# Causal attention: later keys of diagonal tiles set to zero by VectorE behind the exponentials, in place of mask products ahead of the scores

## The diff under test

The four mask products ahead of a diagonal step's scores go, and the bias products open the banks instead, as in the other steps. Behind each of the two exponentials of such a step VectorE multiplies the first 128 queries of two heads, in place in SBUF, by a tile of ones and zeros (`keep_key`, with a minimum against 3e38 in the same instruction). The weighing, GpSimd's sum and VectorE's own sum in the last unit wait for these products in diagonal steps. The masks in the row tiles, for the maxima, stay.

```diff
@@ -901,6 +901,7 @@
 NR = len(ROWS)
 assert NR == NS
 LEAD = NR + 2
+MASK_PARTS = 2
 
 HEAD_AT = [0, 2, 1, 3]
 CHUNK_LAST = [max(s for s in range(NS) if STEPS[s][0] == c) for c in range(CQ)]
...
@@ -1002,6 +1003,12 @@
 
 
 EARLIER_SUMS = summed_by(UNITS - 2, NS - 1)
+
+
+def masked_by(u, s):
+
+    diagonal = [kt >= TPB * c for c, kt in STEPS]
+    return sum(diagonal) * u + sum(diagonal[:s + 1])
 
 
 def first_weights(sp, core, wq1, wq2, wk):
...
@@ -1310,41 +1318,34 @@
             def scores(u, s):
                 c, kt = STEPS[s]
                 r, w = divmod(u, 2)
-                off, diagonal = step_width(s), kt >= TPB * c
-                to = []
-                if diagonal:
-                    for j in range(HPT):
-                        if j % 2 == 0:
-                            to.append(take_pair(("score", u, s, j // 2)))
-                        pe.matmul(to[j // 2][:, j % 2, off:off + P], ident_b[:, :], later_key[:, :],
-                                  start=True, stop=True)
+                off = step_width(s)
                 if kt == 0:
                     pe.wait_ge(bias_ready, u * CQ + c + 1)
                 for a in range(2):
-                    if not diagonal:
-                        to.append(take_pair(("score", u, s, a)))
+                    to = take_pair(("score", u, s, a))
                     for j in (2 * a, 2 * a + 1):
                         rows = slice(j * HD, (j + 1) * HD)
-                        pe.matmul(to[a][:, j % 2, off:BLK], ones_b[rows, :],
-                                  bias[u % 2][rows, c * BLK + off:(c + 1) * BLK],
-                                  start=not diagonal, stop=False, skip_group_check=diagonal)
+                        pe.matmul(to[:, j % 2, off:BLK], ones_b[rows, :],
+                                  bias[u % 2][rows, c * BLK + off:(c + 1) * BLK], start=True, stop=False)
                     for j in (2 * a, 2 * a + 1):
-                        last = pe.matmul(to[a][:, j % 2, off:BLK], strip(kT[w][r % 2], j, kt * P, (kt + 1) * P),
-                                         strip(qT[w][r % 2], j, c * BLK + off, (c + 1) * BLK), start=False, stop=True,
-                                         skip_group_check=diagonal)
+                        last = pe.matmul(to[:, j % 2, off:BLK], strip(kT[w][r % 2], j, kt * P, (kt + 1) * P),
+                                         strip(qT[w][r % 2], j, c * BLK + off, (c + 1) * BLK), start=False, stop=True)
                     last.then_inc(scored, 1)
 
             def weigh(u, s):
                 c, kt = STEPS[s]
                 r, w = divmod(u, 2)
                 off = step_width(s)
-                first, final = kt == 0, s == CHUNK_LAST[c]
+                first, final, diagonal = kt == 0, s == CHUNK_LAST[c], kt >= TPB * c
                 if first and u * CQ + c:
                     pe.wait_ge(y_copied, u * CQ + c)
                 if first and c == 0 and w == 0 and r % 2 == 0:
                     pe.wait_ge(fill_copied, FREED_BY_ACT[NTH[("v", r // 2, 3)]])
                 for j in range(HPT):
-                    pe.wait_ge(exped, (u * NS + s) * 2 + j // 2 + 1)
+                    if diagonal:
+                        pe.wait_ge(masked, MASK_PARTS * masked_by(u, s - 1) + min(j // 2 + 1, MASK_PARTS))
+                    else:
+                        pe.wait_ge(exped, (u * NS + s) * 2 + j // 2 + 1)
                     at = kt * 2 * P + r % 2 * P + (w * 2 + j % 2) * HD
                     last = pe.matmul(bank[6][HEAD_AT[j] * HD:(HEAD_AT[j] + 1) * HD, off:BLK],
                                      v_rows[r // 2 % 2][:, at:at + HD], held(u, s)[:, j, off:BLK],
...
@@ -1570,6 +1571,8 @@
                 c, kt = STEPS[s]
                 off, g, n = step_width(s), u * NS + s, summed_by(u, s)
                 pool.wait_ge(exped, 2 * g + 2)
+                if kt >= TPB * c:
+                    pool.wait_ge(masked, MASK_PARTS * masked_by(u, s))
                 if kt == 1:
                     pool.wait_ge(weighed, g)
                 if n > 1:
...
@@ -1620,6 +1623,7 @@
             for i in range(2):
                 v.did(dve.memset(maxima[i][:, :], -3e38))
             dve.wait_ge(pconst, 2)
+            v.did(dve.tensor_scalar(keep_key[:, :], mask[:, :], -1.0, 1.0, ALU.is_ge, ALU.mult))
             v.did(dve.tensor_copy(later_key[:, :], mask[:, :]))
             v.did(dve.tensor_copy(ident_b[:, :], core["ident"][:, :]))
             v.did(dve.tensor_reduce(select[:, :], core["ident"][:, :].rearrange("p (g q) -> p q g", q=QT),
...
@@ -1643,10 +1647,21 @@
                         maxima[u % 2][:, :].rearrange("p (h q c) -> p h q c", h=HPT, q=QT)[:, 2 * a:2 * a + 2, qt, kc],
                         pair_banks(("row", u, n, a))[:, :, 0:width], AX.X, ALU.max).then_inc(row_max, 1)
 
+            def drop_later(u, s):
+
+                off, g = step_width(s), u * NS + s
+                for a in range(2):
+                    dve.wait_ge(exped, 2 * g + a + 1)
+                    own = held(u, s)[:, 2 * a:2 * a + 2, off:off + P]
+                    dve.scalar_tensor_tensor(own, own, 3e38, keep_key[:, :].unsqueeze(1).to_broadcast([P, 2, P]),
+                                             ALU.min, ALU.mult).then_inc(masked, 1)
+
             def share_sum(u, s):
                 c, kt = STEPS[s]
                 off, g, n = step_width(s), u * NS + s, summed_by(u, s) - EARLIER_SUMS
                 dve.wait_ge(exped, 2 * g + 2)
+                if kt >= TPB * c:
+                    dve.wait_ge(masked, MASK_PARTS * masked_by(u, s))
                 if kt == 1:
                     dve.wait_ge(weighed, g)
                 if n > 1:
...
@@ -1767,6 +1782,8 @@
                         early_turn(0, NORM_AT[i + 1, 0])
                     if i == NS - 2 and u + 1 < UNITS:
                         negate(u + 1)
+                    if STEPS[i][1] >= TPB * STEPS[i][0]:
+                        drop_later(u, i)
                     if row_in(u, i):
                         row(*row_in(u, i))
                     for place in range(2):
```

More of the change, by code:

```diff
@@ L1054, in phase_rest @@
         after_part = sb("after_part", 2)
+        keep_key = sb("keep_key", P)
         ident_b, later_key, mask = sb("ident_b", P, BF16), sb("later_key", P, BF16), sb("mask", P)
@@ L1069, in phase_rest @@
         out_done, out_added = sem("out_done"), sem("out_added")
-        shared = sem("shared")
+        shared, masked = sem("shared"), sem("masked")
         turn_ready, high_kept = sem("turn_ready"), sem("high_kept")
```

## The program it belongs to

```python
scores = jnp.einsum('bhqd,bhkd->bhqk', q, k2) * scale
causal = jnp.tril(jnp.ones((T, T), dtype=bool))
scores = jnp.where(causal, scores, jnp.finfo(scores.dtype).min)
p = jax.nn.softmax(scores, axis=-1)
y = jnp.einsum('bhqk,bhkd->bhqd', p, v2)
...
y = y1 - lam * y2
```

## The kernel as it stood

| | |
|---|---|
| time, median of 3 (lowest to highest) | 2116.13 us (2113.49 to 2116.81) |
| profiled execution: span on the chip | 2112.1 us |
| busy over the span: PE, DVE, ACT, POOL | 2028.2, 1288.4, 856.5, 879.5 us |
| attention's steps, first to last mask product | 825 to 1738 us |
| mask products of the scores (L1319) | 512, each 0.219 us as modelled |
| TensorE idle ahead of these products | 12.3 us: 8.2 until row maxima (L1642), 4.1 until exponentials (L1499) |

### One profiled run, no edit

How to read it: one execution, slowest core, us unless ns; L and a number is a source line. 1 busy time by engine, 2 the same in 40 slices (tenths; PEclk the granted TensorE clock), 3 DMA queues, 4 the chain that set the end, 5 groups by cost and what they waited for, 6 DMA issues and landing times.

```text
span 2112.1 us, 29403 instructions
## 1 busy us (share of the span) xinstructions
PE 2028.2 (96%) x11783; PEld 901.3 (43%) x11824; DVE 1288.4 (61%) x1854; ACT 856.5 (41%) x1307; POOL 879.5 (42%) x457
## 2 busy tenths in 40 slices
PE   8998999999999999999999999999999889899999
PEld 3444444444444445343434434343433334444444
DVE  5868687747755734455555555555557664775634
ACT  4534353335434322434443434434443442443431
POOL 3756585600000001667666666766666681000000
PEclk9999999999999999999999999999999999999999
DMA  7111110300000011000100010000000021000001
GB/s 234 35 33 33 30 36 30 115 30 1 1 1 1 1 49 26 1 16 11 21 11 21 1 27 5 16 16 11 6 11 6 18 73 40 1 0 21 21 1 40
DMA packets 68999, 55.53 MB, mean 26 GB/s; under 512 B 36800, under 2 KB 55232, under 8 KB 68608
## 3 DMA queue, kind: packets, MB, share of 16 engines
q1 hardware_dynamic: 61952, 41.07, 6.7%
q10 hardware_dynamic: 6912, 12.59, 1.9%
HBM read 43.02 MB, written 10.62 MB: 25 GB/s over the span
## 4 chain that ended last, share of the span: by engine, by line
PE 53%; DVE 4%; ACT 3%; POOL 2%; issue 1%; DVEq 0%; ACTq 0%; POOLq 0%
PE psum L128 9%; PE psum L1198 8%; PE psum L1288 8%; PE psum L1349 6%; PE psum L152 5%; PE psum L1332 5%; PE psum L1236 3%; PE psum L1328 2%; PE psum L1294 2%; PE psum L1306 2%; DVE b_maxima L1642 2%; POOL b_totals L1579 2%; PE psum L1319 1%; PE psum L1246 1%; ACT b_probs L1499 1%
## 5 line engine op out<-in xcount | busy, mean ns | idle before, releaser
L1579 POOL TENSOR_TENSOR b_totals<-b_totals,b_probs 128x2048 f32<-128x2048 f32 (+5 forms) x160 | 504.0, 3150 | 312.0 <-ACT b_probs L1499 306.0
L1642 DVE TENSOR_REDUCE b_maxima<-psum 128x2 f32<-128x1024 f32 (+3 forms) x384 | 350.6, 954 | 391.5 <-PE psum L1294 233.8
L1499 ACT ACTIVATE b_probs<-psum 128x1024 f32<-128x1024 f32 (+3 forms) x320 | 228.7, 766 | 249.6 <-PE psum L1332 233.0
L447 PE MATMUL psum<-hT,a_win 128*128 128x512 f32 x640 | 293.5, 602 | 2.6 <-DVE a_parts L751 1.2
L128 PE MATMUL psum<-hT,b_early 128*128 128x512 f16 x1024 | 228.8, 383 | 9.8 <-DVE b_middle L214 6.9
L128 PE MATMUL psum<-hT,W 128*128 128x512 f16 x1024 | 226.1, 381 | 3.7 <-DVE a_win L214 3.6
L447 PEld LDWEIGHTS psum<-hT,a_win 128*128 128x128 f32 x640 | 120.5, 193 | 131.3 <-issue 129.8
L128 PEld LDWEIGHTS psum<-hT,b_early 128*128 128x128 bf16 x1024 | 100.3, 99 | 135.7 <-issue 10.6
L128 PEld LDWEIGHTS psum<-hT,W 128*128 128x128 bf16 x1024 | 100.3, 98 | 125.3 <-DVE a_win L214 6.5
L1555 POOL MEMSET b_mask<- 128x128 f32 x1 | 0.2, 205 | 350.9 <-POOLq L279 350.9
L680 POOL TENSOR_TENSOR a_parts<-a_parts 128x512 bf16<-128x512 bf16 x48 | 60.1, 1253 | 133.4 <-DVE a_parts L754 133.4
(11 more groups left out here) (232 smaller groups left out, 3286.9 us busy)
## 6 DMA issues: line engine op xcount, KB each, us to landing
a_parts<-in_w_guT ACTq DMA_DIRECT2D x32, 256.0 KB, 2.8
ternary<-W SPq DMA_DIRECT2D x1, 6144.0 KB, 18.0
a_win<-in_w_inT SPq DMA_DIRECT2D x20, 256.0 KB, 7.8
a_parts<-in_w_pT ACTq DMA_DIRECT2D x16, 256.0 KB, 2.6
b_down<-lam_rows SPq DMA_DIRECT2D x32, 128.0 KB, 2.7
b_early<-ternary SPq DMA_DIRECT2D x8, 512.0 KB, 8.2
out<-x SPq DMA_DIRECT2D x16, 256.0 KB, 2.2
x<-in_x SPq DMA_DIRECT2D x3, 1024.0 KB, 8.0
```

The source lines that it names most:

```text
L447: last = pe.matmul(ring(s, j), win[:, at:at + P], core["hT"][:, (i * KT + k) * BLK:(i * KT + k + 1) * BLK], start=(k == 0), stop=(k == KT ...
L1499: act.activation(held(u, s)[:, 2 * a:2 * a + 2, off:BLK], pair_banks(("score", u, s, a))[:, :, off:BLK], ACT.Exp, scale=SCALE).then_inc(ex ...
L1579: pool.tensor_tensor(acc, acc, held(u, s)[:, own, off:BLK], ALU.add).then_inc(summed, 1)
L1642: dve.tensor_reduce(maxima[u % 2][:, :].rearrange("p (h q c) -> p h q c", h=HPT, q=QT)[:, 2 * a:2 * a + 2, qt, kc], pair_banks(("row", u, ...
```

## Forecast, written ahead of the run

The prediction took TensorE to set the time, busy 524 of 540 us in the stage's middle. From 2116 us it took 28 us for removed mask products and added 10 us for later row maxima: 2098 us, range 2087 to 2113 us.

## On the chip

The kernel now needs 2.9% more time.

The changed kernel takes 2176.11 us (2174.25 to 2177.82, 4 runs) against 2115.1 us (2113.49 to 2116.81, 4 runs): 1.0291 times the time before, 95% interval 1.0277 to 1.0306. The profiled execution has a span of 2176.0 us, before 2112.1 us. The forecast was 2098 us, faster.

A forecast was written before the change was run, and what follows sets the result against it.

The forecast's parts named there:

- The price of a product beside GpSimd: VectorE's 256 products in diagonal steps: about 0.4 us each, 0.83 us where GpSimd adds at the same time.
- What is removed: Four mask products in each of 128 diagonal steps leave TensorE's stream: 0.22 us shorter per step, 28 us in all.
- What is added, without the stalls: VectorE multiplies before taking row maxima in diagonal steps: about 0.5 us lost per unit in short steps, 10 us in all.
- idle time: VectorE, busy 313 of 540 us in the stage's middle, was to fit 100 to 210 us more, mostly off the path.
- the microsecond of slack: Long steps were said to have a microsecond of slack for later row maxima; only short ones would lose time.
- The way to the other side: Every product takes 0.83 us, delaying maxima and weighing 0.4 us in 128 steps: 51 against 28 us, 2139 us; slower 0.12.

## Review

### Why the prediction was wrong

The change is slower because VectorE's new products have two operands in SBUF and stand still whenever GpSimd is in the middle of an instruction, most often one of its sums of the probabilities. 98 of the 256 began in that state and took 1.54 us in the mean, up to 3.61, in place of 0.42. With a one-operand instruction in their place, of the same length and with the same waits, the kernel took 2101.1 us instead of 2176.1: the stalls cost 75.0 us. The price of a product beside GpSimd is the step of the prediction that failed.

*What is removed.* The prediction read 0.22 us per diagonal step (a step whose scores had a mask) off two changes of step in TensorE's timeline, 28 us in 128 steps. With the mask products gone and nothing put in their place the kernel took 2091.5 us, 23.8 us under the 2115.3 us before. The mechanism was right, the size 4 us high.

*What is added, without the stalls.* The prediction took 0.4 us for a product and 10 us for the whole, for row maxima that come later. A product that met no GpSimd instruction took 0.42 us, and the one-operand version costs 9.6 us over the version with nothing added; without stalls 2098 us would have been 3.1 us from the time. The size was right, the reason given for it is not shown: TensorE waited for row maxima ahead of the bias products 6.1 us with one operand and 4.9 us with nothing added, so most of the 9.6 us lies elsewhere.

*The step that failed.* The prediction took 0.83 us as the most that a product beside GpSimd would cost, from sums over 256 elements in the last unit of the attention, where VectorE and GpSimd both add, and filed 100 to 210 us more of VectorE under idle time. The total was not far off: 158 x 0.42 + 98 x 1.54 = 217 us, 0.85 us in the mean. What it missed is that 0.83 us was not a slower rate but a wait for another engine's instruction: it is the mean of two sums, 0.69 and 0.97 us, and each ended 0.28 us behind the GpSimd instruction beside which it began. So the delay is not spread over all products. It comes in pieces as long as what is left of a GpSimd instruction, and a sum of GpSimd over 2048 elements lasts 4.5 us, almost a whole step. A piece of 3 us cannot be hidden in the microsecond of slack that the prediction gave the long steps, without a row for it.

The warning stood in the profile before: VectorE's sum over 256 elements beside GpSimd took longer, 0.83 us, than a two-operand instruction over 512 elements elsewhere, 0.68 us, and its four sums over 1024 elements in the same unit took 1.23, 1.23, 2.38 and 2.94 us. GpSimd was busy 360 of 540 us in the middle of the attention, in instructions of up to 4.5 us, and no VectorE instruction of the attention's work ahead of the last unit read two tensors from SBUF: the maxima, the reciprocals and the output sums take one, or none. The Trainium skill states the rule in "SBUF — State Buffer", section "Who interferes with whom": a VectorE instruction with two SBUF inputs contends with a GpSimd instruction that reads SBUF, and whichever was issued first holds the shared ports to its end. The traces agree: 95 of the 98 products end 0.28 us behind the GpSimd instruction beside which they began, and in the last unit of the kernel before, a GpSimd sum that began 0.04 us behind VectorE's took 3.40 us in place of 2.35.

*The way to the other side.* The prediction named late maxima and weighing, 0.4 us in most diagonal steps, 51 us in all and 2139 us, and gave slower 12 in 100. The direction and the path were those measured, the parts and the price were not: 74 of the 256 products, not all, took over 0.6 us, and what was added cost 9.6 + 75.0 = 85 us.

*How the stall reaches TensorE.* TensorE waits for row maxima that stand behind a stalled product: 29 us ahead of the scores' bias products, where the one-operand version has 6. With the products moved behind the maxima that wait fell to 7 us, but the weighing then waited 50 us for the products themselves, and the kernel took 2198.8 us. So neither order cures it. Part of the price is TensorE's clock: with the stalls the granted clock was 0.95 and 0.96 in two long stretches of the attention, with one operand 1.00 and 0.99, and a weighing that had taken 1.06 us at 2.4 GHz took 1.94 us at 1.2 GHz behind a wait of 1.17 us. The two profiled executions differ by 77.8 us: TensorE stood idle 29.6 us more (115.4 against 85.8), and the same 11271 instructions were busy 48.2 us more (2060.6 against 2012.4). By the mean granted clock of the two, 0.973 and 0.990, an estimated 38 of these 48 us are the clock; what the rest is was not taken apart.

With GpSimd's sums cut to one query and the products left as they are, the kernel took 2091.1 us. So neither the product nor its place is dear by itself; the meeting with long GpSimd instructions is.

### What to carry to other kernels

Before work is moved to VectorE, count its operands in SBUF and look at what GpSimd runs in that stage: a two-operand instruction can be held for what is left of the longest GpSimd instruction, whatever its own size, and so can everything queued behind it. Idle time of VectorE says nothing on this; the minimum, median and maximum of one form do: here a maximum eight times the median was a wait inside an instruction. If a mask has to be applied beside a busy GpSimd, a form with one SBUF operand, or shorter GpSimd instructions, are the things to try; neither was tried here with the mask kept whole, and the next part has a one-operand instruction that was held too.

### What the runs showed of the hardware

A stalled VectorE instruction is shown as busy, not as idle: the stalls, 107 us, are inside the 197.8 us of the products' line and in none of VectorE's waits.

The products stood for GpSimd; GpSimd's 160 sums kept their mean of 3.15 us, but only one of them began while a product ran. The stall has both directions. In the last unit of the kernel before, where both engines add, the one that began first kept its time:

```profile
1723.07 1.23 DVE L1655 TENSOR_TENSOR b_totals<-b_totals,b_probs 128x1024 f32<-128x1024 f32 x1 [2.02 <-ACT b_probs L1499]
1723.11 3.40 POOL L1579 TENSOR_TENSOR b_totals<-b_totals,b_probs 128x1024 f32<-128x1024 f32 x1 [4.02 <-ACT b_probs L1499]
...
1728.78 2.35 POOL L1579 TENSOR_TENSOR b_totals<-b_totals,b_probs 128x1024 f32<-128x1024 f32 x1
1729.28 2.94 DVE L1655 TENSOR_TENSOR b_totals<-b_totals,b_probs 128x1024 f32<-128x1024 f32 x1
```

VectorE first: 1.23 us, and GpSimd's sum 3.40. GpSimd first: 2.35 us, and VectorE's sum 2.94.

Reductions with one SBUF operand ran at 0.42 us beside the same sums, 131 times of 131; "SBUF — State Buffer" in the Trainium skill, in the same section, says of such a reduction that it never contends on this chip, and the trace agrees.

One operand is no guarantee for every instruction. Four of the kernel before subtract and multiply by one value per partition, with one tensor read from SBUF and written back to SBUF:

```profile
L1736 DVE TENSOR_SCALAR b_early_rows<-x,b_e_mv,b_e_inv x4: 540/1096/3949, 1664.1 to 1682.4; 128x512 f32<-128x512 f32 x4
```

The one that met no GpSimd instruction took 0.54 us; the one of 3.95 us began inside a GpSimd sum of 4.5 us and ended 0.29 us behind it.
